# A new order of the opening on every engine, with matmuls on constants between TensorE's first stages

**Profiler page.** The page is one execution under the profiler, slowest core; times in us unless marked ns, Lnnn a source line. Parts: engine busy times, 40 slices in busy tenths (PEclk is TensorE's granted clock), DMA queues, the critical chain, the costliest instruction groups (busy, mean ns, idle before and its releaser), DMA issues.

```text
span 441.4 us, 9405 instructions
## 1 busy us (share of the span) xinstructions
PE 394.4 (89%) x3624; PEld 275.1 (62%) x3624; DVE 347.2 (79%) x663; ACT 216.7 (49%) x550; POOL 318.0 (72%) x377
## 2 busy tenths in 40 slices
PE   0763689999999999999999898899999999999964
PEld 0562358778788787687887656656565554554543
DVE  2533969889888998898989889899998874883734
ACT  1277344647648466566483354554644444343331
POOL 4034357878879688788887997769989994794711
PEclk9955879999999999999999999999999999999969
DMA  8900000000000000000002014600000000000000
GB/s 289 398 3 1 1 1 1 1 1 1 2 2 1 1 1 2 3 1 1 1 1 97 1 48 145 189 4 3 0 1 0 1 3 0 1 12 2 13 0 24
DMA packets 5308, 13.94 MB, mean 32 GB/s; under 512 B 784, under 2 KB 1936, under 8 KB 5264
## 3 DMA queue, kind: packets, MB, share of 16 engines
q1 hardware_dynamic: 5264, 13.35, 8.8%
HBM read 12.83 MB, written 0.52 MB: 30 GB/s over the span
## 4 chain that ended last, share of the span: by engine, by line
PE 75%; DVE 10%; POOL 6%; ACT 5%; issue 2%; DMA 1%; POOLq 0%; DVEq 0%; SPq 0%; ACTq 0%
PE ps L795 23%; PE ps L588 6%; PE ps L590 5%; PE ps L589 5%; PE ps L563 5%; PE ps L787 4%; PE ps L663 3%; PE ps L498 3%; PE ps L620 3%; PE ps L532 3%; PE ps L596 3%; PE ps L868 2%; POOL gy L1644 2%; PE ps L520 2%; PE ps L873 2%
## 5 line engine op out<-in xcount | busy, mean ns | idle before, releaser
L1307 DVE TENSOR_TENSOR gy<-ps,gate 128x512 f32<-128x512 f32 x128 | 84.9, 684 | 11.0 <-PE ps L590 8.3
L1644 POOL TENSOR_TENSOR gy<-gy 128x512 f32<-128x512 f32 x62 | 81.8, 1319 | 13.2 <-DVE gy L1307 13.1
L1710 POOL TENSOR_TENSOR g_lo<-gy,g_hi 128x512 fp32r<-128x512 f32 x54 | 71.0, 1338 | 12.9 <-ACT g_hi L1138 12.6
L1578 DVE TENSOR_TENSOR gy<-ps,oT_all 128x512 f32<-128x512 f32 x84 | 54.6, 681 | 15.5 <-PE ps L787 15.3
L588 PE MATMUL ps<-wv_hi,srcT_hi 128*128 128x512 f32 x128 | 59.2, 462 | 4.4 <-DVE gy L1307 3.4
L1138 ACT ACTIVATE g_hi<-gy 128x512 fp32r<-128x512 f32 x54 | 33.8, 630 | 37.1 <-DVE gy L1578 25.8
L589 PE MATMUL ps<-wv_lo,srcT_hi 128*128 128x512 f32 x128 | 51.0, 399 | 0.0
L590 PE MATMUL ps<-wv_hi,srcT_lo 128*128 128x512 f32 x128 | 51.0, 398 | 0.0
L1646 POOL TENSOR_TENSOR gy<-gy 128x256 f32<-128x256 f32 x62 | 47.1, 759 | 4.9
L795 PE MATMUL ps<-g_lo,wo_hi 64*128 64x512 f32 x160 | 50.4, 626 | 0.0
L1710 POOL TENSOR_TENSOR g_lo<-x_att,g_hi 128x512 fp32r<-128x512 f32 x26 | 34.6, 1334 | 10.2 <-ACT g_hi L1138 10.0
(11 more groups left out here) (204 smaller groups left out, 853.7 us busy)
## 6 DMA issues: line engine op xcount, KB each, us to landing
oT_all<-in_Wv SPq DMA_DIRECT2D x8, 512.0 KB, 11.4
big_w<-in_Wo SPq DMA_DIRECT2D x8, 512.0 KB, 3.6
x_all<-in_x SPq DMA_DIRECT2D x1, 512.0 KB, 3.5
c_all<-in_ctx SPq DMA_DIRECT2D x1, 512.0 KB, 4.3
gy<-in_mask SPq DMA_DIRECT2D x1, 512.0 KB, 6.1
Wq_sb<-in_Wq SPq DMA_DIRECT2D x1, 512.0 KB, 7.1
Wk_sb<-in_Wk SPq DMA_DIRECT2D x1, 512.0 KB, 7.9
late_w<-in_const_sel SPq DMA_DIRECT2D x1, 512.0 KB, 3.5
```

What stands on the lines that cost most here:

```text
L1307: dve.tensor_tensor(gy[:, h % 4], Y[h % 2].rearrange("p (e n) -> p e n", e=E), gate[:, i % 2, 0, h, :].unsqueeze(2).broadcast_to([P, E, HD ...
L1578: dve.tensor_tensor(g_ring[(STEPS * hf + s) % RING], BC[s % 4], oT_all[:, 2 * quad + pair, hf * HTOK:(hf + 1) * HTOK], ALU.mult).then_inc( ...
L1644: pool.tensor_tensor(g[:, :, 0:4, :], g[:, :, 0:4, :], g[:, :, 4:8, :], ALU.add).then_inc(f_es.sem, 1)
L1710: pool.tensor_tensor(g_lo[:, q % 4, :], g_ring[(STEPS * hf + s) % RING], g_hi[:, q % 4, :].bitcast(F32), ALU.subtract).then_inc(p_lo.sem, 1)
```

**Timings so far.**

| what | before |
|---|---|
| time, median of 3 runs | 443.41 us (442.18 to 445.94) |
| profiled execution: own time, span | 443.18 us, 441.4 us |
| TensorE matmul (PE) | 394.4 us busy, 89% |
| VectorE (DVE) | 347.2 us, 79% |
| GpSimd (POOL) | 318.0 us, 72% |
| ScalarE (ACT) | 216.7 us, 49% |
| mean granted TensorE clock | 0.956 of 2.4 GHz |
| chain that ended last, by engine | PE 75%, DVE 10%, POOL 6%, ACT 5%, issue 2%, DMA 1% |

**Computes.**

```python
x = x + xattn(layernorm(x), ctx, mask)      # 16 heads of 8; softmax over the 64 context tokens
x = x + ffn(layernorm(x))

def xattn(x, kv, mask):
    q = layer_norm(x) @ w_q;  k, v = split(layer_norm(kv) @ w_kv)
    att = softmax(where(mask == 0, -1e9, q @ k.T * 8 ** -0.5))
    return (att @ v) @ w_proj + b_proj

def gate(src, Wsel):                        # sigmoid, the 2 largest of 8 experts kept
    s = sigmoid(src @ Wsel)
    return s * one_hot(top_k(s, 2)).sum()

def ffn(src):                               # 16 heads of 64, 8 experts
    q, k = rope(src @ Wq), rope(src @ Wk)
    v = sum over e of gate(src, Wsel_v)[h, e] * (src @ Wv[h, e])
    o = softmax(q @ k.T / 8) @ v
    src = layer_norm(src + sum over h, e of gate(src, Wsel_o)[h, e] * (o[h] @ Wo[h, e]))
    return layer_norm(src + relu(src @ W1 + b1) @ W2 + b2)
```

**Modification.** Four things are changed, all ahead of the first `tile` call. TensorE runs matmuls on constants, whose results nothing reads, at five places (`BUSY`: 26, 20, 4, 8 and 4 of them), and takes tile 1's transposes of probabilities after tile 0's projections. ScalarE rounds the first four pieces of `Wv` ahead of tile 0's exponentials, the others between tile 0's steps, and takes tile 1's exponentials after tile 0's logits. VectorE takes tile 0's softmax maximum ahead of the statistics of tiles 2 to 7, and splits pieces 3 to 7 of `Wv` at other places. GpSimd splits pieces 0, 1 and 2 instead of 4, 5 and 6, ahead of the second `x_rstd`. TensorE waits for each piece of `Wv` at the head that uses it, no longer for all at the first.

```diff
+        WV_DVE, WV_POOL = (3, 4, 5, 6, 7), (0, 1, 2)
+        BUSY = (26, 20, 4, 8, 4)
@@ TensorE, f_value
                     if first(i):
                         pe.wait_ge(xs_x2.sem, xs_x2.at(1))
-                        pe.wait_ge(wv_split.sem, 3)
-                        pe.wait_ge(wv_split_dve.sem, 5)
+
+                if first(i) and h % 2 == 0 and h // 2 in WV_DVE:
+                    pe.wait_ge(wv_split_dve.sem, WV_DVE.index(h // 2) + 1)
+                if first(i) and h % 2 == 0 and h // 2 in WV_POOL:
+                    pe.wait_ge(wv_split.sem, WV_POOL.index(h // 2) + 1)
@@ TensorE, opening
+            def keep_busy(src, bank, n):
+                for k in range(n):
+                    pe.matmul(ps[:, bank, :], src[:, 0:P], src[:, 0:512], start=True, stop=True)
+            ones_b = v[:, :, :].rearrange("p h n -> p (h n)").bitcast(BF16)
+            cst_b = masked[:, 0:4, :].rearrange("p t n -> p (t n)")
+            pe.wait_ge(set_pool.sem, 1)
+            keep_busy(ones_b, 3, BUSY[0])
             pe.wait_ge(loads["vec"].sem, 16 * VEC_LOADS)
...
             x_scores(1, 0)
+            keep_busy(cst_b, 3, BUSY[1])
             x_ptrans(0)
             x_scores(1, 1)
             x_values(0, 0)
             x_values(0, 1)
+            keep_busy(cst_b, 3, BUSY[2])
             x_otrans(0)
-            x_ptrans(1)
             x_out(0)
-
+            keep_busy(cst_b, 3, BUSY[3])
             g_transpose(0)
...
             f_project(0, 1)
+            x_ptrans(1)
             x_values(1, 0)
             x_values(1, 1)
+            keep_busy(cst_b, 6, BUSY[4])
             x_otrans(1)
@@ ScalarE, opening
             x_norm(1)
+            round_wv(0, 4)
             x_exp(0)
             x_att_copy(0)
-            round_wv(0, 2)
-            x_exp(1)
-            round_wv(2, 5)
+            round_wv(4, 6)
             x_ot_copy(0)
-            x_att_copy(1)
-            round_wv(5, 6)
+            round_wv(6, 7)
             x_keep(0)
+            round_wv(7, 8)
             x_src(0)
             g_src(0)
             g_src_hi(0)
             g_logit(0)
             g_plus_one(0)
-            round_wv(6, 8)
+            x_exp(1)
+            x_att_copy(1)
@@ VectorE, opening
             x_blocks(1)
-            x_stats(HEAD_TILES, TILES)
             dve.wait_ge(loads["vec"].sem, 16 * VEC_LOADS)
             x_bias(0)
             x_soft(0)
+            x_stats(HEAD_TILES, TILES)
+            wv_low(3)
+            wv_low(4)
+            x_divide(0)
             x_soft(1)
-            for k in range(3):
-                wv_low(k)
-            x_divide(0)
             x_end(0)
+            dve.wait_ge(fs_r.sem, fs_r.at(0))
+            wv_low(5)
+            wv_low(6)
+            f_low_part(0)
             x_bias(1)
-            wv_low(3)
-            f_low_part(0)
             g_top2(0, 0, 13)
-            wv_low(7)
             x_divide(1)
             x_end(1)
+            wv_low(7)
@@ GpSimd, opening
             x_rstd(0, 0, HEAD_TILES)
-            x_rstd(1, HEAD_TILES, TILES)
...
-            wv_low(4)
+            for k in WV_POOL:
+                wv_low(k)
+            x_rstd(1, HEAD_TILES, TILES)
             f_rstd(0)
-            wv_low(5)
-            wv_low(6)
             g_gates(0)
```

**Estimate beforehand.** It took the first 59 us to be bound by one chain hopping between engines. Gains of 10.6 us, perhaps 1.5 more, against costs of 1.5 and 1, were left at 10.4 net: 433.0 us, range 427.5 to 439.0.

**Effect.** The kernel now needs 1.1% less time.

| what | before | after |
|---|---|---|
| time, median of 13 runs each | 444.77 us (442.18 to 445.94) | 439.13 us (436.69 to 442.80) |
| ratio after to before, 95% interval | | 0.9889 (0.9859 to 0.9919) |
| profiled execution: own time, span | 443.18 us, 441.4 us | 442.80 us, 441.0 us |
| TensorE matmul | 394.4 us, 89% | 413.4 us, 94% |
| VectorE, GpSimd, ScalarE | 347.2, 318.0, 216.7 us | 344.3, 318.9, 216.5 us |

The kernel is 1.1% faster, about 4.9 us by the ratio; 10.4 us had been forecast. The two profiled executions are not typical: the one of before is 1.6 us under its median, the one of after is the slowest of its thirteen. Their spans differ by 0.4 us only, so the totals of these two profiles must not be subtracted.

A forecast was written before the change was run, and what follows sets the result against it.

The forecast's parts named there:

- filler matmuls in that wait should hold the high level: TensorE, waiting for tile 0's exponentials: constant matmuls keep the clock high, saving about 1.8 us on values, 1 us on transposes.
- 20 fillers that might outlast the exponentials: TensorE ahead of tile 0's transposes: a feared cost of 1 us if the constant matmuls end after the exponentials.
- Tile 0's maximum 1.6 us sooner: VectorE: tile 0's maximum started at 21.27 us behind later tiles' statistics, its scores ready at about 19.65; 1.6 us goes.
- The division 2.8 us sooner, as it waits no longer for tile 1: Tile 0's division started 3.3 us after its values, behind Wv splits paced by tile 1's exponentials; 2.8 us goes.
- From division to projection sum 1.8 us less: Tile 0, division to projection sum: 3.35 us with tile 1's transposes in between; about 1.8 us goes.
- The add of 1.89 us, 1.6 us less: 128x128 add at 42.59 us, slow while GpSimd ran its Wv split; moving that split early gives 1.6 us.
- The feared 1.5 us of holds on tile 0's own work: GpSimd's moved Wv splits fall on tile 0's VectorE work and may hold it for about 1.5 us.
- Tile 1's chain overlaps the top-2 steps as before, and gives 1.5 us more: Tile 1's later chain still overlaps the top-2 steps; its half-clock pieces may give 1.5 us more.
- A microsecond won in the opening comes off the end almost whole: After the first gated value at 59.03 us TensorE is nearly full, so time won earlier should shorten the kernel almost fully.

**Why the prediction was wrong.**

The direction was right and the order of calls did what it should ahead of the projection sum; the size was not right: 10.4 us were forecast, 433.0 us with a range of 427.5 to 439.0, and the kernel took 439.13 us. The main cause of the measured gain is the order: with it and without any constant matmul the kernel took 437.65 us against 444.78, 1.5%, as much as the whole change. Half of it comes from the handling of Wv (alone 440.81 against 444.56 us), half from taking tile 0 ahead of tile 1 and of the statistics (441.36 against 444.56). No run shows a gain from the constant matmuls: in the old order they made the kernel slower, 446.00 against 444.78 us, ratio 1.004 (1.001 to 1.007), and in the new order the kernel took 439.13 us with them and 437.65 without.

**The step that failed: "filler matmuls in that wait should hold the high level".** The forecast took 2.8 us for this and charged 1 us for 20 fillers that might outlast the exponentials. It took for granted that the level is high when the fillers start, as it was in the one execution that it had. In the profiled execution of the change the clock fell to half level at 12.8 us, after TensorE had waited from 9.97 us on, and stayed there until 29.8 us, though TensorE was nearly always busy. The 20 fillers took 6.4 us and TensorE reached tile 0's transposes 4.8 us after the exponentials were done. Against that, the transposes and values behind them, at the high level, saved 0.9 and 1.55 us. That is a loss of 2.3 us where 1.8 had been forecast as a gain. This execution is the slowest of thirteen, so 2.3 us is the loss of a bad case; that there is no gain in the median either is what the 437.65 us without them show.

The fillers do hold the clock when the level is high as they start: in one execution of the old order the 20 took 4.49 us and ended inside the exponentials. That cannot be counted on, as the ten executions of that kernel ranged from 443.21 to 449.25 us. The kernel before and the one with only the early maximum give TensorE the same instructions, and both started them at 12.35 us, yet the scores took 2.28 us in the profile of the one and 4.01 in that of the other. Of the ten profiles of this case four have 4.01 us there and six 2.28 to 2.54. The Trainium skill, in "TensorE: Matmul & The Clock Gate", Part 1, says that the low clock is the default which activity releases, and that the moment of change depends on where a kernel's first matmul falls in a window that runs on its own, and so varies from run to run. The traces agree that it varies, but by far more than the half microsecond that the page gives: from the same start the level was high from about 16.8 us on in the kernel before, while with the early maximum alone the transposes at 26.55 us still took 1.97 us, the half-level time.

**The sum itself.** The gains add up to 10.6 us, with the 1.5 us for tile 1 to 12.1; less 1.5 for GpSimd and 1 for the fillers that makes 9.6 and not the 10.4 that was forecast.

**Tile 0's maximum 1.6 us sooner.** Right in the order of calls, but it took the scores' speed for granted. In the profile of the change, with the scores at half level, the maximum started at 22.32 us instead of 21.27; without fillers, with the scores in 2.43 us, at 20.31. Done alone, the step gave a ratio of 1.000 (0.998 to 1.003).

**The division 2.8 us sooner, as it waits no longer for tile 1.** Right. Without fillers it started at 32.45 us instead of 36.65, although the values before it ran at half level; 0.04 us behind their end instead of 3.3. In the profile of the change it started at 35.98, 0.05 us behind their end.

**From division to projection sum 1.8 us less.** Measured 2.38 us instead of 3.35 without fillers and 2.49 with them: 0.9 to 1.0 us. The term was oversized.

**The add of 1.89 us, 1.6 us less.** The add did get shorter, to 0.28 us, both with the change and with the handling of Wv alone. But almost none of that was on the chain. The chain of before, start and length (`x_s` is the add, `sg` the reciprocal and `eq` the comparison with which the top-2 steps begin):

```profile
42.59 1.89 DVE x_s L1193
...
45.81 1.68 DVE sg L1257
...
47.97 1.31 DVE eq L1264
```

The reciprocal needs tile 0's logits from ScalarE, and these were ready at 45.61 us. So the add and what followed it on VectorE held the chain for some 0.1 to 0.2 us. Another 0.86 us had been there unseen: the comparison at 47.97 took 1.29 us, where it takes 0.43 in the change, while GpSimd split a piece of Wv from 46.63 to 48.99. From projection sum to the end of the top-2 steps the change takes 11.74 us instead of 13.37. That is 1.6 us less, but for other reasons than forecast and so by luck: about 0.9 for the comparison, and 0.7 for two matmul steps at the high instead of the half level. The Trainium skill's "SBUF — State Buffer", section "SBUF: two separate sides", says that a VectorE operation with two SBUF inputs and a GpSimd operation that reads SBUF exclude each other for a whole instruction. The trace before agrees: the add ended 0.1 us after a GpSimd split that ran from 41.99 to 44.34 us, and the comparison 0.3 us after the other. The feared 1.5 us of holds on tile 0's own work did not show in the profile of the change; with the handling of Wv alone an add of tile 0 took 1.56 us while GpSimd split Wv, and tile 0's maximum started at 22.80 us instead of 21.27.

**Tile 1's chain overlaps the top-2 steps as before, and gives 1.5 us more.** This failed too. Tile 1's exponentials now start only behind tile 0's logits, and tile 1's own steps are the chain from there on (`p_f` are its exponentials, `L534` its values, `L748` fillers, `L542` the transposition of its output):

```profile
43.41 3.29 ACT p_f L950 x16
...
48.95 2.47 PE ps L534 x64
...
51.75 1.49 PE ps L748 x3
53.24 0.23 PE ps L542
```

Tile 1's values used to be ready 1.9 us ahead of the end of the top-2 steps; now they end 1.2 us behind it (51.42 and 50.21), so what the top-2 steps won does not count. Behind the values the last group of fillers (L748), at half level, held tile 1's output transposition until 53.24 us, though its input was ready at 52.04: from the end of tile 1's values to the first gated value it took 5.57 us, and 4.55 without fillers. In all, from projection sum to first gated value it was 19.03 us before, 18.52 with the change and 18.87 without fillers. The forecast had counted 3.1 us there, 1.6 for the add and 1.5 for tile 1; 0.5 and 0.2 came.

**A microsecond won in the opening comes off the end almost whole.** Nearly. At 284 to 287 us TensorE waits for about 2 us between the tiles and the output experts. In the profile of the change the clock fell there, to 0.66 from 285 to 290 us; in that of before it stayed at 1.00, and this costs about 1.6 us (the change leads by 2.0 us at the first gated value and by 0.4 at the end). It is the profile of before that is the exception: the clock fell between 280 and 295 us in eight of the ten profiles of this case, and stayed up only in that of before and in that of the handling of Wv alone.

By the ratios, then, the new order is worth 6.7 us, where the forecast's terms for it, without those for the clock, come to 6.3 (1.6, 2.8, 1.8 and 1.6, less 1.5 for GpSimd). The profiles show 5.2 us of it ahead of tile 0's projection sum and 0.2 between this and the first gated value; where the rest lies is not shown. The terms for the clock (2.8, and 1.5 for tile 1, less 1) come to 3.3 us; the fillers gave at best nothing. Whether they cost anything in the new order stays open, as 0.989 (0.986 to 0.992) and 0.985 (0.981 to 0.989) overlap. Open too is what they do in the new order when they start at the high level: all three profiles with 20 or 8 of them there started at half.

**What to carry to other kernels.**

Put filler work on an in-order engine only where it ends before the awaited result at the slow clock as well; 20 matmuls of 128x512 took 4.5 us at the high level, and 6.4 to 6.8 us where they started at half. This is a condition for no loss and no promise of a gain: no run here gained by fillers, and with 8 instead of 20, still 1.5 us too long, the kernel took 438.64 us, no less than without any (437.65). In an opening bound by a chain that hops between engines, look for side work (rounding, splitting, statistics, the next tile) that stands ahead of the chain in some engine's program order, and move it to where that engine idles during the loads; for the rounding and splitting of Wv alone this gave 3.8 us (440.81 against 444.56). A long instruction beside an idle or waiting engine is not yet time won: look for what else the next step waited for. An add that shrank by 1.6 us moved the chain by 0.1 to 0.2. When a clock that differs from execution to execution takes part, subtract medians or ratios, never two profiled spans.

**What the runs showed of the hardware that was not expected.**

- The granted clock in the profile reads 1.00 until its first recorded change, whatever the level is. In the profile with only the early maximum it is 1.00 from 17 to 27 us, yet the scores took 4.01 us and the transposes 1.97, both half-level times. Durations of known matmuls tell the level better than that column, and in such a profile the mean clock of the page is too high by it. The single executions bear this out: of the 53 of the kernel before in the three groups of experiments, the ten with the highest mean clock (0.975 to 0.979) are the slowest, at 445.34 to 445.88 us.

Busy time by stretch of that kernel, with the granted clock in the third column from the end, and its timeline:

```profile
17.00:22.00 5.00, 4.93 (x35) 3.69 (x34) 1.30 (x5) 0.00 (x0) 0.00 (x0) 1.00 0.98 386
22.00:27.00 5.00, 3.13 (x20) 2.24 (x19) 4.31 (x25) 3.38 (x16) 0.50 (x2) 1.00 0.02 6
```

```profile
17.80 4.01 PE L498 MATMUL ps<-x_kT,x_qd 32*128 32x64 f32 x32
...
26.55 1.97 PE L520 MATMUL ps<-params,x_p 128*128 128x128 f32 x8 [1.87 <-ACT x_p L932]
```

- In the profile of the change, a TensorE that was busy from 12.8 to 29.8 us but for short waits stayed at half level all that time. In the kernel before the level was high from about 16.8 us on, after a start at 12.35 us. Why it rises early in one execution and late in another was not tried beyond leaving the first 26 constant matmuls out: the scores still took 4.01 us.
- Executions of one kernel spread by 3.8 us (before), 6.1 us (after) and 6.0 us (old order with fillers).
